# Two tiles' 98 columns in one product and divided probabilities in a four-layer vision transformer on one core

## The edit

In big, quant, conv, memory and mix, products that had 98 columns take both tiles of a step at once, 196 columns, with the valid columns of both lanes as moving operand; their waits are for both lanes, their outputs lie in other PSUM banks, and the copies behind them take both lanes too. In the big attention VectorE sums and divides the probabilities before they are transposed; the value product then yields the heads already turned (latent values as weights, the probabilities of four heads as 196 columns), and two copies of half the partitions each, one on ScalarE and one on VectorE, take the place of the division behind the product, the four transposes and their copy. The late weights' loads wait for the first two fetches of the routed rows. Fetches 2 and 3 are issued by GpSimd behind the keys of steps 0 and 1. Of the shared down products one stands in front (`EARLY = 1`) and seven behind. `oT` is cleared once at the start. Longer diff parts of the same kind (ScalarE and VectorE of the quant stage, VectorE of the memory stage) are left out.

```diff
 AHEAD = 4
-EARLY = 3
+EARLY = 1
 LINES = 6
 LC = HEADS * LINES
...
     return i * LANES + (lane + 1)
+
+
+def after(i):
+
+    return i + 1
...
         rqT = cut.take([P, LANES, P])
         hq = cut.take([P, LANES, QC, P], F8)
         mixed = cut.take([P, LANES, 2, DC, P])
-        q0T = mixed.rearrange("p l j c t -> p l (j c) t")
+        q0T = mixed.rearrange("p l j c t -> p (l j c t)").rearrange("p (m l t) -> p m l t", m=BIG_C, l=LANES)
         kact = cut.take([P, LANES, DC, P])
         hid = kact
+        kact2 = kact.rearrange("p l c t -> p (l c) t").rearrange("p (c l) t -> p c l t", l=LANES)
         shifted = cut.take([P, LANES, DC * PAIR, SLOT + 1])
         zeros = cut.take([P, HALF])
 
             names = " ".join(f"x{k}" for k in range(r - 1))
             v = ap.rearrange(f"{names} (b s) -> {names} b s", b=PAIR)
             return v[(slice(None),) * r + (slice(0, TOK),)]
+
+        def both_lanes(ap):
+
+            return ap.rearrange("p l (b s) -> p l b s", b=PAIR)[:, :, :, 0:TOK]
+
+        def all_images(ap):
+
+            return ap.rearrange("p (l b s) -> p l b s", l=LANES, b=PAIR)
 
...
                         mm.then_inc(e["fold_o_psum"], 1)
 
                 def steps(nxt, cur):
-                    for l in lanes(cur):
-                        pe.wait_ge(e["q"], done(cur, l))
-                        pe.wait_ge(e["lat"], done(cur, l))
+                    if cur is not None:
+                        pe.wait_ge(e["q"], done(cur, LANES - 1))
+                        pe.wait_ge(e["lat"], after(cur))
+                    for l in lanes(cur):
                         pe.wait_ge(e["latV"], done(cur, l))
                         pe.wait_ge(room["room"], room.done(cur, l))
 
                                 for b in range(PAIR):
                                     mm = pe.matmul(
                                         bank(l, 2 + g)[half(b), m * TOK:(m + 1) * TOK],
-                                        q0T[half(g), l, m, half(b)],
+                                        q0T[half(g), m, l, half(b)],
                                         latT[half(g), l, SLOT * b:SLOT * b + TOK],
                                         start=True, stop=True)
                         mm.then_inc(e["scores"], 1)
                     yield
                     if cur is None:
                         pe.wait_ge(e["fold_q"], 2)
-                    for l in lanes(nxt):
-                        pe.wait_ge(s["xT"], s.done(nxt, l))
-
+                    if nxt is not None:
+                        pe.wait_ge(s["xT"], s.done(nxt, LANES - 1))
                         for c in range(DC):
-                            pe.matmul(compact(bank(l, 1)[:, 0:VALID]), wd0[:, c], images(xT[:, l, c]),
+                            pe.matmul(all_images(bank(0, 1)[:, 0:LANES * VALID]), wd0[:, c], both_lanes(xT[:, :, c]),
                                       start=(c == 0), stop=(c == DC - 1))
+                    for l in lanes(nxt):
                         for c in range(DC):
-                            mm = pe.matmul(bank(l, 1)[:, P:P + RANK], xT[:, l, c], wd0[:, c, 0:RANK],
+                            mm = pe.matmul(bank(l, 1)[:, 256:256 + RANK], xT[:, l, c], wd0[:, c, 0:RANK],
                                            start=(c == 0), stop=(c == DC - 1))
                         mm.then_inc(e["lat_psum"], 1)
+                    if nxt is not None:
+                        n = LANES * VALID
                         for m in range(BIG_C):
                             for c in range(DC):
-                                mm = pe.matmul(compact(bank(l, 0)[:, m * VALID:(m + 1) * VALID]),
-                                               q_fold[:, c, m].rearrange("p g r -> p (g r)"), images(xT[:, l, c]),
+                                mm = pe.matmul(all_images(bank(m // 2, 0)[:, m % 2 * n:(m % 2 + 1) * n]),
+                                               q_fold[:, c, m].rearrange("p g r -> p (g r)"), both_lanes(xT[:, :, c]),
                                                start=(c == 0), stop=(c == DC - 1))
-                        mm.then_inc(e["q_psum"], 1)
+                            if m % 2 == 1:
+                                mm.then_inc(e["q_psum"], 1)
...
                     yield
                     for l in lanes(cur):
                         pe.wait_ge(e["pT"], done(cur, l))
-                        w = RANK + 1
-                        for m in range(BIG_C):
+                        for b in range(PAIR):
                             for g in range(2):
-                                for b in range(PAIR):
-                                    mm = pe.matmul(
-                                        bank(l, 2 + g)[half(b), m * w:(m + 1) * w],
-                                        pT[SLOT * g:SLOT * g + TOK, l, m, half(b)],
-                                        latV[SLOT * g:SLOT * g + TOK, l, b], start=True, stop=True)
+                                mm = pe.matmul(heads_of(l, g)[:, :, b, 0:TOK], latV[SLOT * g:SLOT * g + TOK, l, b],
+                                               pT[SLOT * g:SLOT * g + TOK, l, :, SLOT * b:SLOT * b + TOK],
+                                               start=True, stop=True)
                         mm.then_inc(e["o_psum"], 1)
                     yield
                     yield
                     for l in lanes(cur):
-                        pe.wait_ge(e["on"], done(cur, l))
-                        for c in range(BIG_C):
-                            mm = pe.transpose(bank(l, 2)[:, c * P:(c + 1) * P],
-                                              on[:, l, c * P:(c + 1) * P], ident[:])
-                        mm.then_inc(e["oT_psum"], 1)
-                    for l in lanes(cur):
-                        pe.wait_ge(e["oT"], done(cur, l))
+                        pe.wait_ge(e["oT_lo"], done(cur, l))
+                        pe.wait_ge(e["oT_hi"], done(cur, l))
                         for c in range(BIG_C):
                             mm = pe.matmul(bank(l, 3)[:, 0:D], oT[:, l, c], o_fold[:, c],
                                            start=(c == 0), stop=(c == BIG_C - 1))
...
                     for l in lanes(cur):
                         act.wait_ge(e["shifted"], done(cur, l))
                         nc.scalar.activation(probs[:, l, :, 0:TOK], probs[:, l, :, 0:TOK], ACT.Exp,
-                                             scale=float(BIG_HD) ** -0.5).then_inc(e["probs"], 1)
+                                             scale=float(BIG_HD) ** -0.5).then_inc(e["exps"], 1)
                     yield
                     for l in lanes(nxt):
                         act.wait_ge(e["q_psum"], done(nxt, l))
-                        nc.scalar.copy(images(q0T[:, l]),
-                                       compact(bank(l, 0)[:, 0:BIG_C * VALID].rearrange("p (m t) -> p m t", m=BIG_C))
+                        nc.scalar.copy(q0T[:, 2 * l:2 * l + 2].rearrange("p m l (b s) -> p m (l b) s", b=PAIR)[:, :, :, 0:TOK],
+                                       bank(l, 0)[:, 0:2 * LANES * VALID].rearrange("p (m q s) -> p m q s", m=2, s=TOK)
                                        ).then_inc(e["q"], 1)
                     yield
...
                     for l in lanes(cur):
-                        act.wait_ge(e["oT_psum"], done(cur, l))
-                        nc.scalar.copy(oT[:, l], bank(l, 2).rearrange("p (c t) -> p c t", c=BIG_C)
-                                       ).then_inc(e["oT"], 1)
+                        act.wait_ge(e["o_psum"], done(cur, l))
+                        nc.scalar.copy(images(oT[half(0), l]), heads_of(l, 0)[:, :, :, 0:TOK]).then_inc(e["oT_lo"], 1)
...
+                    for l in lanes(cur):
+                        dve.wait_ge(e["exps"], done(cur, l))
+                        rd = rden[:, l, 0:BIG_HEADS]
+                        second.link(nc.vector.tensor_reduce(rd, probs[:, l, :, 0:TOK], AX.X, ALU.add))
+                        second.link(nc.vector.reciprocal(rd, rd))
+                        nc.vector.tensor_tensor(probs[:, l, :, 0:TOK], probs[:, l, :, 0:TOK], spread(rd, 2, TOK), ALU.mult
+                                                ).then_inc(e["probs"], 1)
+                    yield
+                    if nxt is not None:
+                        dve.wait_ge(e["lat_psum"], done(nxt, LANES - 1))
+                        nc.vector.tensor_copy(both_lanes(latT), all_images(bank(0, 1)[:, 0:LANES * VALID])
                                               ).then_inc(e["lat"], 1)
                     yield
                     for l in lanes(cur):
                         dve.wait_ge(e["o_psum"], done(cur, l))
-                        w = RANK + 1
-                        o = banks(l, 2, 2)[:, :, 0:4 * w].rearrange("p g (m d) -> p g m d", m=4)
-                        rd = rden[:, l, 0:BIG_HEADS].rearrange("p (g m) -> p g m", g=2)
-                        second.link(nc.vector.reciprocal(rd, o[:, :, :, RANK]))
```

(174 more changed lines are left out.)

34 lines of the change are left out of this document (18 added, 16 removed).

## What the kernel has to compute

```python
h = _L0_tok_ref(x, W1, b1, W2, b2)              # patches 768 -> silu -> 256
# layer 0: "big" attention, 8 heads of 64, keys and values from a latent of 64
q = (x @ Wq.T).reshape(b, t, N_HEADS, HEAD_DIM)
kv_latent = x @ Wkv_down.T
k = (kv_latent @ Wk_up.T).reshape(b, t, N_HEADS, HEAD_DIM)
v = (kv_latent @ Wv_up.T).reshape(b, t, N_HEADS, HEAD_DIM)
scores = jnp.einsum('bqhd,bkhd->bhqk', q, k) * scale
attn = jax.nn.softmax(scores, axis=-1)
out = jnp.einsum('bhqk,bkhd->bqhd', attn, v)
# ... out @ Wo.T; then 1 shared and 8 routed experts (top 2), added back per token:
out = (shared + routed) / (N_SHARED + TOP_K)
# layer 1: "lines" attention (16 heads), then "quant" FFN:
h = jax.nn.relu(jnp.einsum('bsd,hd->bsh', x, w1) + b1)      # 1024 wide, rounded to fp8
out = jnp.einsum('bsh,dh->bsd', hq, wq) + bq
# layer 2: "conv" attention (16 heads, scores convolved over heads and keys),
#          then "memory" FFN (top 8 of 1024 slots)
# layer 3: "rope" attention (16 heads), then "mix" FFN:
out = r * jnp.einsum('btc,dc->btd', k_act, W_v)
```

## Where the time went without the edit

| | before |
|---|---|
| time, median of 3 (lowest to highest) | 796.34 us (796.03 to 799.18) |
| the profiled execution | 796.49 us, span 794.7 us |
| PE busy | 640.6 us (81%) |
| PEld (weight loads, beside PE) | 487.4 us (61%) |
| VectorE (DVE) busy | 426.2 us (54%) |
| ScalarE (ACT) busy | 235.5 us (30%) |
| GpSimd (POOL) busy | 162.9 us (20%) |
| mean granted TensorE clock | 0.89 |
| chain that ended last | PE 61%, DVE 23%, ACT 5%, POOL 4%, issue 3%, DMA 2% |

### One profiled run, no edit

One profiled execution on the slowest core, in us unless ns is written; L12 is line 12 of the kernel. 1 busy time (PEld: TensorE's weight loads), 2 busy tenths in 40 slices (PEclk: granted clock), 3 DMA queues, 4 the chain that ended last, 5 costly groups with the idle time before them and its releaser, 6 DMA issues.

```text
span 794.7 us, 12782 instructions
## 1 busy us (share of the span) xinstructions
PE 640.6 (81%) x5031; PEld 487.4 (61%) x5031; DVE 426.2 (54%) x1029; ACT 235.5 (30%) x531; POOL 162.9 (20%) x242
## 2 busy tenths in 40 slices
PE   5999878999999945766689888887877756897686
PEld 5987765556665633533479787776565543555465
DVE  0156454211121136778854687566756546877865
ACT  1353232122222203533543143342211131433332
POOL 2020014400000047443511231122110003311310
PEclk9999976999999986778989999999688876989789
DMA  8970013401111195000000000000000000000001
GB/s 279 397 315 2 2 58 143 145 14 43 51 40 54 34 290 177 18 1 1 0 2 1 1 3 2 2 2 1 1 0 1 0 0 1 1 1 1 1 11 31
DMA packets 28426, 42.24 MB, mean 53 GB/s; under 512 B 6849, under 2 KB 24145, under 8 KB 27090
## 3 DMA queue, kind: packets, MB, share of 16 engines
q1 hardware_dynamic: 26834, 37.26, 13.6%
q0 software_dynamic: 1536, 4.20, 1.6%
HBM read 33.30 MB, written 8.14 MB: 52 GB/s over the span
## 4 chain that ended last, share of the span: by engine, by line
PE 61%; DVE 23%; ACT 5%; POOL 4%; issue 3%; DMA 2%; SPq 0%; DVEq 0%; ACTq 0%; POOLq 0%
PE ps L999 8%; PE ps L1020 4%; PE ps L1815 4%; PE ps L959 3%; PE ps L564 3%; PE ps L1443 3%; PE ps L1617 3%; PE ps L2003 2%; PE ps L1589 2%; PE ps L688 2%; PE ps L725 2%; PE ps L1989 2%; PE ps L474 2%; DVE arena L1657 2%; PE ps L459 2%
## 5 line engine op out<-in xcount | busy, mean ns | idle before, releaser
L373 POOL TENSOR_TENSOR rstd<-meanvar,eps 128x1 f32<-128x1 f32 x64 | 12.2, 191 | 316.9 <-DVE meanvar L368 316.9
L999 PE MATMUL ps<-experts,xT 128*128 x160 | 72.2, 594 | 2.2 <-ACT xT L1061 2.2
L1150 DVE TENSOR_TENSOR on<-on,ps 128x512 f32<-128x512 f32 x20 | 13.7, 687 | 75.1 <-ACT on L1067 75.1
L414 PE MATMUL ps<-w_ident,xn 128*128 128x128 f32 x112 | 22.5, 323 | 38.9 <-DVE xn L382 38.7
L419 ACT COPY xT<-ps 128x256 f32<-128x256 f32 x48 | 16.0, 375 | 120.1 <-PE ps L414 120.1
L999 PEld LDWEIGHTS ps<-experts,xT 128*128 128x128 f32 x160 | 30.2, 190 | 32.5 <-issue 31.6
L414 PEld LDWEIGHTS ps<-w_ident,xn 128*128 128x128 f32 x112 | 14.1, 161 | 52.5 <-issue 44.7
L1185 POOL DMA_INDIRECT experts<-y_slots,slot_out x16 | 15.9, 996 | 135.6 <-DMA y_slots<-y 131.3
L1020 PE MATMUL ps<-experts,oT 128*128 x160 | 38.1, 381 | 1.0 <-DVE y L1157 1.0
L1067 ACT ACTIVATE on<-ps 128x512 f32<-128x512 f32 x20 | 12.0, 598 | 87.9 <-PE ps L999 87.9
L376 POOL TENSOR_TENSOR rstd<-rstd,half_power 128x1 f32<-128x1 f32 x64 | 36.0, 562 | 5.0
(11 more groups left out here) (278 smaller groups left out, 1470.6 us busy)
## 6 DMA issues: line engine op xcount, KB each, us to landing
experts<-in_moe_up SPq DMA_DIRECT2D x8, 1024.0 KB, 13.2
experts<-in_moe_down SPq DMA_DIRECT2D x8, 512.0 KB, 15.0
x_slots<-padded SPq DMA_DIRECT2D x1, 2560.0 KB, 13.3
arena<-x_slots SPq DMA_DIRECT2D x20, 128.0 KB, 2.2
y_slots<-y SPq DMA_DIRECT2D x20, 128.0 KB, 1.7
arena<-in_patches SPq DMA_DIRECT2D x1, 2304.0 KB, 12.4
experts<-in_q_w SPq DMA_DIRECT2D x2, 1024.0 KB, 6.8
common<-in_moe_up SPq DMA_DIRECT2D x1, 1024.0 KB, 13.6
```

The lines of the kernel that those rows point to most:

```text
L414: mm = pe.transpose(bank(lane, 0)[:, c * P:(c + 1) * P], x[:, c * P:(c + 1) * P], ident[:])
L999: mm = pe.matmul(ps[half_of(g), 4 + 2 * (i % 2) + side, 0:FF], xgT[:, i % 2, c, half_of(g)], by_expert[:, owners[i * SIDES + g], at:at + F ...
```

## Expected

TensorE was taken as the bound where products are widened. Gains of 7 + 12 + 7 + 4 + 3 + 3 = 36 us, less 5 for waits and lost clock, gave 765 us; about 805 us if gaps lowered the clock.

## Timing with the edit

The kernel now needs 2.4% less time.

The changed kernel takes 777.87 us (777.49 to 778.28, 4 runs) against 796.18 us before (793.12 to 799.18, 4 runs): a ratio of 0.9761, 95% interval 0.9733 to 0.9788. That is 18.3 us less, where 31 were forecast.

The account below looks back on a forecast made before the run.

Parts of the forecast that it names:

- The cost of a wide product: Widened products: by columns a 196-column record costs about 0.17 us against 0.114 for 98, saving 7 us in quant.
- Conv: Conv attention: key and query products lie on the chain to VectorE's key blocks; about 2 us a step, 7 in all.
- The big attention: Big attention: wider products, no four transposes, copy or division behind the value product; 12 us, step 15.6 to about 12.6.
- the new value path: Big attention: dropping four transposes per tile, their ScalarE copy and the 0.7 us division gives 8 of the 12 us.
- The down products and the rows' return: Routed rows: their return held VectorE up 3.74 us; 3 us taken, gained as the first routed block starts earlier.
- The lines keys: Lines attention: keys stood behind four GpSimd issues until 311.49 us; moving these gives 3 us.
- The other side: Big, quant and conv: TensorE gaps could take granted clock from 0.95 to 1.00 down to 0.76, giving about 805 us.
- Memory and mix: Memory and mix stages: the change should give 4 us there.
- The 5 us taken off for waits and clock: Whole kernel: 5 us off the 36 us sum for waits on both lanes and clock lost where TensorE has gaps.

## Review

### Why the time fell by 18 us and not by 31

**The cause.** The kernel went from 796.18 to 777.87 us, 19.0 us less in the two profiled executions. The change won most where TensorE was full and got less to do: in the big attention 6.2 us, and in the quant stage 5.1 us (it took 52.60 us with the old products alone put back, 47.55 without). Mix gave 3.1 us, memory with rope 2.3, and the way between the shared up products and the lines attention 3.4. The conv attention, from which 7 were forecast, gave nothing (92.51 us with its old products alone put back, 92.47 without), and lines came out 0.7 us longer. Quant, big, conv and the place around the routed blocks were tested by kernels; lines, memory and mix are read from the traces alone.

**The cost of a wide product: right.** The prediction took a 196-column record (a float32 product of one weight block is two records) at 0.17 us against 0.114 us for 98, by columns. It measured 22.1 / 128 = 0.173 us. In quant 7 us were forecast from it and 5.1 to 5.3 came: TensorE's second products now need both lanes' relu, and wait 0.5 us for it in each of three steps. With quant alone put back the kernel took 782.15 us instead of 777.87.

**Conv: the step that failed most.** The prediction put 7 us on conv, since the chain of waits ran through its key and query products to VectorE's key blocks. The chain shows the one releaser that came last, and here two came together: in one step before the change the products were done at 495.03 us and VectorE with its part of the softmax of the other pair at 495.13 us, and the other two full steps had the same tie. Shortening the products by 1 us a step uncovered VectorE, whose order had not changed. With conv alone put back the kernel took 777.26 us, and the stage 92.51 us against 92.47. What VectorE saved by copying both tiles at once (1.32 us instead of 1.83 in such a step), it lost again on the key blocks (4.72 instead of 4.01); all eight take it 18.3 us instead of 15.4. GpSimd multiplies the other half at the same time, and now runs beside 3.8 us of VectorE's part instead of 3.1. The first step, which has no softmax ahead of its copies, did win 2.0 us, but the score products of the next three ran at a lower granted clock (0.60 to 1.00 against 0.71 to 1.00 with conv put back) and took 1.2 us more. At equal clocks the merge would be worth about 1 us, an estimate from these rows, and not 7. The same multiplication on VectorE took 1.08 us at its shortest, after GpSimd's had ended, and 2.62 us at its longest, beside it. The Trainium skill ("SBUF — State Buffer", section "Who interferes with whom") says that a VectorE tensor_tensor with both inputs in SBUF contends with GpSimd's reads. The trace agrees: both inputs lie in SBUF, and the longest is 2.4 times the shortest.

**The big attention: right in kind, half in size.** The prediction said 12 us, a step of 12.6 us instead of 15.6, four times over. A step took 13.3 us. Two things were missed. First, only three of the four steps won: at the four output projections the changed kernel is ahead by 2.10, 4.41, 6.73 and 6.83 us. The last step won only 0.1 us, as it has both lanes' sums and divisions on its chain (2.6 us) and, at a granted clock of 0.50, value products of 2.81 us. Its projection then took 4.50 us instead of 3.86 (granted clock 0.82 against 0.94), and 6.2 us were left. Second, the value products became dearer: 64 records of 65 columns took 1.18 us a step, and 16 of 196 columns take 1.54 us, 0.28 ns against 0.49 ns a column. By the code, the old ones paired each half of the rows with both halves of the output partitions; the new ones keep each half of the rows to the same half of the output, which makes two pairs and not four. That this is the reason is argued and not shown. The Trainium skill ("TensorEngine Tiling (Array Packing)", section "Key Properties") says that different tiles can load and multiply in parallel. The trace fits in that the time for a column rose to 1.7 times when two tiles were left of four; no kernel here used four with the new layout. With only the wide products kept in this stage, a step took 14.79 us and the kernel 781.75 us: 0.8 us of a step is theirs and 1.5 us the new value path's, where the prediction had given them 4 and 8 of the 12 us. Over the stage, the products gave 2.7 us and the value path 3.5.

**The down products and the rows' return: right in size, and in the main in cause.** The prediction took 3 us, gained as the first routed block starts earlier, and 3.4 came: behind the up products the first routed block came 3.3 us sooner (4.05 us instead of 7.38), and the rest of the way to lines changed by 0.3 us. What it did not say is that the undisturbed return could have given the same without the move. Three kernels show it. With the late weights loaded at once and the move kept, the way from the first routed block to lines stayed at 141.05 us. With three products in front again and the wait kept, it took 137.32 us. With both undone it took 141.21 us (141.37 before the change). So the wait of the late loads is worth 3.9 us with three products in front and nothing with one, and the move is worth 3.3 us ahead of the routed blocks: either alone gives about what both give. With seven products behind, VectorE's adds, each behind its 1.73 us of products, end at 281.57 us, and VectorE comes to the first routed rows 11.9 us after their fetch was issued; that hides a return that took 12.1 us before.

**The lines keys: failed.** The prediction gave 3 us to issuing GpSimd's fetches behind the keys. GpSimd's key blocks did start 2.7 us earlier, beyond the lead of 9.57 us that the kernel had at the start of lines, but the score products behind them only 1.1 us: the two key blocks took 4.84 us instead of 3.00, now beside VectorE's. No kernel undid this part alone. The changed kernel's lead was still 11.24 us at the score products of the last full step, and 8.83 us at the end of lines, so lines lost it there, and 2.0 of these 2.4 us are two pieces at a lower clock. The windows over the second of them, before and after, show it (span, PE, PEld, DVE, ACT, POOL busy, granted clock, DMA share, GB/s):

```profile
374.78:378.00 3.22, 2.98 (x16) 2.48 (x16) 3.12 (x5) 1.38 (x4) 0.77 (x1) 1.00 0.02 5
```

```profile
364.37:368.78 4.41, 4.38 (x13) 3.39 (x14) 3.25 (x4) 1.12 (x3) 0.77 (x1) 0.57 0.01 2
```

The same products ran at full clock (2.4 GHz) before and mostly at half (1.2 GHz) after: four transposes and eight records of 256 columns took 0.66 and 1.99 us before, and 1.12 and 3.31 us after. In both, TensorE had little to do ahead of the score products that stand in front of this piece (busy 0.00 of 6.00 us before, 2.12 of 6.88 after) and ran them at a granted clock of 0.60 and 0.50, in 4.66 and 5.49 us. The code of that step is the same. The stage went from 101.17 to 101.91 us, and to 104.60 us with three products in front, where two steps met the low clock. Why the clock rose sooner in one than in the other is open; no kernel changed it alone.

**The other side.** That gaps would take the clock of big, quant and conv down to 0.76, for about 805 us, did not happen: a big step and quant ran at 1.00 after, too, and conv between 0.86 and 1.00 in stretches of a step, as before between 0.93 and 1.00.

**Memory and mix: a little better than said.** 4 us were forecast, 5.4 came with rope's 0.4. No kernel put either back, so their causes are not shown.

**The 5 us taken off for waits and clock: about right in kind.** The new wait in quant costs 1.5 us, the lower clock in conv's score products 1.2 and in lines 2.0. They lie inside the stages' figures above; only the wait follows from the change for certain.

### What to carry to other kernels

- Before a shortened product is counted as a gain, look at when its consumer is free: the chain of waits names one of two paths that end together. In the timeline, compare the end of the product with the end of the consumer's own work; while the consumer's order stays, the gain is at most their distance.
- A merge that doubles the columns pays where a narrow product costs more than its columns (0.114 us for 98, 0.173 for 196) and TensorE is never idle; count it per pipelined step, look at the first and last step by themselves, and look at what the wait for both halves makes TensorE wait for.
- Two changes that each take away the same wait do not add: undo each alone and both together before keeping both. Compare the piece that the change can touch, and take out pieces with the same code at another granted clock (the up products took 22.64 to 23.86 us).

### What the hardware showed unexpectedly

- Fewer and wider small products were dearer in the big attention: 64 records of 65 columns, over all four pairs of a half of the rows and a half of the output, cost 1.18 us, and 16 of 196 columns over two such pairs 1.54 us.
- Starting GpSimd and VectorE together on halves of one multiplication made VectorE's part 4.72 us instead of 4.01 in conv, and in lines GpSimd's 4.84 instead of 3.00.
